# First attention of a small vision tower: decay from a product of cumulative sums, group norm on image rows, last pair read from PSUM

## The chip, the cores and the metric

The kernel runs on one core of one Trainium2 chip. The metric is device time in microseconds (us) of one execution, measured from outside the profiler; lower is better. Engines: PE is TensorE, DVE is VectorE, ACT is ScalarE, POOL is GpSimd, SP is SyncE, which here only issues DMAs.

## The reference

Sixteen images give 38 tokens each (608 tokens, 256 features). Four residual blocks follow: a gated linear attention, an attention whose values and outputs go through experts, a multi-head attention across images with low-rank-adapted weights ("dora"), and a routed MLP. Each begins with a layer norm. The first block is the one that is changed:

```
q = silu(x Wq); k = silu(x Wk); v = x Wv              # 16 heads of 64
log_alpha = -softplus(x Wa + ba)                      # one number per token and head
cum = cumsum(log_alpha over tokens)
decay[i,j] = exp(cum[i] - cum[j]) for j <= i, else 0
o = ((q k^T) * decay) v
o = (o - mean) / sqrt(var + EPS) * gn_w + gn_b        # mean, var over tokens and features of a head, per image
out = (o * sigmoid(x Wg)) Wo
```

## The kernel before

Features lie on partitions, the 608 tokens on the free axis, in two halves (`hf`) of 304. For attention the tokens are cut into groups of three images (114 tokens, four groups) and two images (76 tokens, two groups). Products that need float32 accuracy are made from three fp32r products (`three`, lines 654 to 656): high by high, high by low, low by high. So every weight piece is split into `w_hi` (ACT, L1158) and `w_lo` (POOL, L1881), and every activation likewise.

The first attention goes over eight **pairs** of heads, c = 0 to 7, in a loop of ten or eleven steps that overlaps stages: in step c an engine works on q, k, decay, scores and g of pair c, on `pv0` (weighted values) and the group-norm sums of pair c-1, on the scaling, gate and split of pair c-2, and PE multiplies pair c-3 with `Wo` (`wo`). Values of four pairs (`v0`) are made ahead of pairs 0 and 4. Each engine has one program, in the order in which its code stands; semaphores tie them.

- **PSUM** has eight banks: four for the output sum (`acc`), four as a ring (`ring`). `psum_order` lists all tiles in order; `open_tile` lets PE write a tile only when the tile four places earlier has been read.
- **PE**, step c: q and k products, `decay` (L723 two fp32r products with `after`, L725 a bf16 product that adds the causal mask), `wo(c-3)`, `pv0` (L751), scores (L761), g, `gn` (L769).
- **ACT**: tanh of q and k (L1197), exp of three decay tiles (L1203), copies of `pv0` (L1210), its square (L1215), weight splits `SPLITS0`, tanh of g (L1223), high part of the gated output (L1231).
- **DVE**: silu of q and k (L1483), scale (L1489), sums over tokens for the group norm (L1497, L1499), scores times decay (L1510), gate (L1517), moments (L1524 to L1528), low part (L1534).
- **POOL**: `decay_steps(c+1)` (L1895, eight multiplications of log_alpha by a triangle, high and low), the shift of pair c-2 (L1916), the split (L1881), then the group-norm power on [128, 16] and four small operations (L1924 to L1928).

After pair 7 the steps c = 8, 9 and 10 bring the last pairs through the same path; then `dora` products and squares, the addition of `acc` to `h` (L1547) and layer norm 1 (PE mean L620). In `psum_order` and on PE, DVE and ACT the norm `fro` of the dora weights stands beside layer norm 1.

Of the kernel before, what the change touches and what calls it, by code (L numbers as in the profile page):

```python
# [58 lines left out]
NVEC = 32  # L59

CST = dict(ident=(0, 128), mean=(128, 128), ones=(256, 128), gn_block=(384, 128), after=(512, 128),
           neg_upto=(640, 128), pos_of=(768, S), image_of=(806, 6 * B), iota=(902, CAP), desc=(911, E0),
           position=(919, S))
NCST = 957

CSB = dict(ident=(0, 128), causal_t=(128, 4 * GMAX), causal_t2=(584, 4 * 76), causal=(888, 4 * GMAX),
           causal2=(1344, 4 * 76), same_pos=(1648, 512), other_image=(2160, 128), select=(2288, 4096))
NCSB = 6384


def psum_order():
# [15 lines left out]
    for c in range(C0 + 1):  # L87
        if c < C0:
            if c % 4 == 0:
                for gi in range(6):  # L90
                    add("dve", "v0", c // 4, gi)
            for name in ("q0", "k0"):
                for hf in halves:
                    add("dve", name, c, hf)
            for i in range(3):
                add("act", "decay", c, i)
        if c >= 1:
            for hf in halves:
                add("act", "pv0", c - 1, hf)
        if c < C0:  # L100
            for i in range(4):
                add("dve", "score0", c, i)
            for hf in halves:
                add("act", "g0", c, hf)
        if c >= 1:
            add("dve", "gn", c - 1)
    for w in range(2):
# [3 lines left out]
    add("dve", "fro")  # L111
# [24 lines left out]
    for c in range(-1, C1):  # L136
        for e in range(E0):
# [4 lines left out]
            if c < C1 - 1 and e < E0 - 2:  # L142
                value(E0 * (c + 1) + e + 2)
            if c < C1 - 1 and e == 6:
# [86 lines left out]
SPLITS0 = {0: (), 1: (5,), 2: (), 3: (6,), 4: (7,), 5: (8,), 6: (9, 10), 7: (11,), 8: (12,), 9: (13,)}  # L231
# [6 lines left out]
def build(nc, io):  # L238
    with ExitStack() as ctx:
# [23 lines left out]
        after = sb("after", [128, 128], F32R)  # L263
        kb_even_odd = sb("kb_even_odd", [128, 2, KC])
        half_b = sb("half_b", [128, C0])
        minus_half = sb("minus_half", [128, B])
# [53 lines left out]
        gsq = cut(T)  # L320

# [5 lines left out]
        steps = [by_group(a[:, 2 * T:2 * T + 1216]) for a in (act_hi, act_lo)]  # L327
# [3 lines left out]
        la, la_abs, la_exp, la_ln, la_hi, la_lo = (cut(96, "p (g n) -> p g n", g=6) for _ in range(6))  # L331
        gsum, gmean = cut(32), cut(32)
        gvar, gstd, gtmp = (cut(16) for _ in range(3))
# [3 lines left out]
        junk = gsq[:, 0:D]  # L337
# [17 lines left out]
        chosen = [cut(T) for _ in range(MASKS)]  # L355
# [1720 lines left out]
```

## Time and profile before

| | us |
|---|---|
| median of 3 runs (482.47 to 484.39) | 484.13 |
| the profiled execution's own time | 485.03 |
| its span, first to last instruction | 483.2 |
| PE busy | 414.3 |
| DVE busy | 288.3 |
| ACT busy | 173.0 |
| POOL busy | 137.4 |

The span is 1.8 us shorter than the execution's own time; the rest lies around the instructions. A busy share is an average over all stages, and the first attention takes only the stretch from about 29 to 181 us. In rows of the trace, the bracket at the end tells how long the engine was idle before and what ended it; "ring" is a tile of the PSUM ring.

### The profile page before, as it was taken

Reading aid. Unit: us, or ns where it says so; the run is one execution under the profiler, and the core shown is the slowest. Engines: PE = TensorE matmul, PEld = TensorE weight load, DVE = VectorE, ACT = ScalarE, POOL = GpSimd, SP = SyncE. Lnnn points to the kernel's source line nnn. Section 1 sums busy time; section 2 is a strip of 40 time slices with the busy share of each in tenths; the row PEclk is TensorE's granted clock in tenths of the full one; section 3 lists DMA queues with packets and bytes.
Section 4 is the critical chain, followed back from the end, with each engine's and each line's share of the span. In section 5 each row is a group of like instructions: output and inputs, shape, how many; then the busy total and the mean of one; then the engine's idle time right before and its main releaser. Section 6 shows DMA issues by size and latency. Waiting matters only on the chain.

```text
span 483.2 us, 8610 instructions
## 1 busy us (share of the span) xinstructions
PE 414.3 (86%) x3401; PEld 371.5 (77%) x3401; DVE 288.3 (60%) x547; ACT 173.0 (36%) x361; POOL 137.4 (28%) x151
## 2 busy tenths in 40 slices
PE   6989988989787558999999998999797977579997
PEld 4668877778776446698998998998784664479997
DVE  0484456766585546765896787787754786640111
ACT  1354544145354237453135134225113334103231
POOL 0249898778896732110000000000000120010000
PEclk9979999999899669679999999999898989759997
DMA  8732210100121110163334355273000000004811
GB/s 307 275 88 85 98 45 1 43 1 23 43 68 43 45 43 0 45 194 102 113 105 135 96 166 163 71 239 103 0 1 1 3 4 1 1 0 133 266 39 52
DMA packets 15399, 39.16 MB, mean 81 GB/s; under 512 B 2744, under 2 KB 4280, under 8 KB 15232
## 3 DMA queue, kind: packets, MB, share of 16 engines
q1 hardware_dynamic: 13776, 37.11, 24.2%
q10 hardware_dynamic: 1584, 1.50, 0.9%
q8 instruction: 27, 0.44, 0.4%
q14 instruction: 12, 0.10, 0.1%
HBM read 37.83 MB, written 0.78 MB: 80 GB/s over the span
## 4 chain that ended last, share of the span: by engine, by line
PE 57%; DVE 21%; POOL 10%; issue 8%; ACT 3%; DMA 1%; DVEq 0%; ACTq 0%; POOLq 0%
PE ring L654 7%; PE ring L655 6%; PE ring L656 6%; POOL act_hl L1895 4%; PE ring L1068 3%; PE ring L1057 3%; PE ring L645 3%; PE acc L654 3%; POOL region_x L1924 3%; PE acc L656 3%; PE acc L655 3%; DVE act_hl L1642 3%; PE ring L634 2%; DVE region_x L1517 2%; DVE region_x L1613 2%
## 5 line engine op out<-in xcount | busy, mean ns | idle before, releaser
L654 PE MATMUL ring<-hn_hi,w_hi 128*128 128x304 f32 x256 | 83.2, 325 | 12.7 <-DVE region_x L1510 7.4
L655 PE MATMUL ring<-hn_lo,w_hi 128*128 128x304 f32 x256 | 79.5, 311 | 0.0
L656 PE MATMUL ring<-hn_hi,w_lo 128*128 128x304 f32 x256 | 79.3, 310 | 0.0
L654 PE MATMUL acc<-act_hl,w_hi 128*128 128x304 f32 x160 | 51.8, 324 | 13.3 <-DVE act_hl L1534 10.7
L654 PEld LDWEIGHTS ring<-hn_hi,w_hi 128*128 128x128 f32 x256 | 50.3, 197 | 16.8 <-DVE region_x L1510 8.6
L1943 POOL TENSOR_TENSOR region_x<-region_x 128x320 f32<-128x320 f32 x8 | 5.8, 724 | 180.3 <-DVE region_x L1725 180.3
L655 PE MATMUL acc<-act_hl,w_hi 128*128 128x304 f32 x160 | 50.7, 317 | 0.0
L656 PE MATMUL acc<-act_hl,w_lo 128*128 128x304 f32 x160 | 50.5, 316 | 0.0
L655 PEld LDWEIGHTS ring<-hn_lo,w_hi 128*128 128x128 f32 x256 | 50.3, 196 | 0.1
L656 PEld LDWEIGHTS ring<-hn_hi,w_lo 128*128 128x128 f32 x256 | 50.3, 196 | 0.0
L1881 POOL TENSOR_TENSOR w_lo<-raw,w_hi 128x1024 fp32r<-128x1024 f32 (+1 forms) x16 | 36.5, 2291 | 37.7 <-ACT w_hi L1158 37.6
L1895 POOL TENSOR_TENSOR act_hl<-region_x,cst 114x456 fp32r<-114x456 f32 (+1 forms) x64 | 44.3, 724 | 6.9 <-PE ring L725 6.8
L1642 DVE TENSOR_TENSOR act_hl<-region_x 128x1216 fp32r<-128x1216 f32 x32 | 45.1, 1420 | 0.8 <-PE acc L656 0.5
L654 PEld LDWEIGHTS acc<-act_hl,w_hi 128*128 128x128 f32 x160 | 32.2, 201 | 14.1 <-issue 14.0
L1158 ACT ACTIVATE w_hi<-raw 128x1024 fp32r<-128x1024 f32 (+1 forms) x30 | 29.4, 990 | 10.9 <-PE acc L656 6.2
L656 PEld LDWEIGHTS acc<-act_hl,w_lo 128*128 128x128 f32 x160 | 32.3, 202 | 0.0
L655 PEld LDWEIGHTS acc<-act_hl,w_hi 128*128 128x128 f32 x160 | 32.3, 202 | 0.0
L1924 POOL TENSOR_TENSOR region_x<-region_x,minus_half 128x16 f32<-128x16 f32 x8 | 27.5, 3437 | 9.1 <-DVE region_x L1528 9.1
L1613 DVE COPY_PREDICATED region_x<-region_x,ring 128x304 f32<-128x304 int32 x56 | 26.1, 498 | 6.6 <-PE ring L656 6.4
L1257 ACT ACTIVATE region_x<-region_x 114x456 f32<-114x456 f32 (+1 forms) x16 | 7.3, 458 | 55.2 <-DVE region_x L1584 55.2
L1849 DVE COPY region_x<-ring 128x288 f32<-128x288 f32 x8 | 3.7, 458 | 29.9 <-PE ring L1068 29.9
L1517 DVE SCALAR_TENSOR_TENSOR region_x<-region_x 128x608 f32<-128x608 f32 x8 | 16.9, 2113 | 7.6 <-POOL region_x L1916 7.5
(217 smaller groups left out, 823.2 us busy)
## 6 DMA issues: line engine op xcount, KB each, us to landing
raw<-in_pieces SPq DMA_DIRECT2D x26, 512.0 KB, 3.9
region_x<-onehot_rows SPq DMA_DIRECT2D x56, 152.0 KB, 3.6
region_x<-in_mlp SPq DMA_DIRECT2D x9, 512.0 KB, 4.9
raw<-in_mlp SPq DMA_DIRECT2D x7, 512.0 KB, 4.0
region_x<-in_patches SPq DMA_DIRECT2D x6, 288.0 KB, 5.1
csb<-in_csb SPq DMA_DIRECT2D x1, 1596.0 KB, 14.4
raw<-in_pieces SPq DMA_DIRECT2D x4, 256.0 KB, 2.9
region_x<-in_wlin ACTq DMA_DIRECT2D x6, 128.0 KB, 5.3
```

The lines of the kernel that those rows point to most:

```text
L645: last = mm(p[i][:, 0:HB * NP], wlin[:, fc, mc * 128:(mc + 1) * 128], patches[:, fc, hf * HB * NP:(hf + 1) * HB * NP], start=(fc == 0), st ...
L654: mm(out, w[0][cols_w], x[0][cols_x], start=start, stop=False)
L655: mm(out, w[0][cols_w], x[1][cols_x], start=False, stop=False)
L656: return mm(out, w[1][cols_w], x[0][cols_x], start=False, stop=stop)
L1057: last = mm(p[:, i * n:(i + 1) * n], w_mlp[m % 6][:, at:at + 128], x_in[:, kc, e], start=(kc == 0), stop=(kc == KC - 1))
L1158: A(w_hi[:, n % SPLIT, 0:width], raw[:, n % RAW, 0:width], ACT.Copy).then_inc(hi_done, 1)
L1517: V.scalar_tensor_tensor(osb[l % 2], tanh_g[l % 3], 1.0, osb[l % 2], ALU.add, ALU.mult).then_inc(gn_gated, 1)
L1613: V.copy_predicated(vt[:, half], chosen[j % MASKS][:, half].bitcast(I32), data).then_inc(dve_evac, 1)
L1642: V.tensor_tensor(act_hl[:, :, o:o + T], gout_hl, chosen[i % MASKS].unsqueeze(1).to_broadcast([128, 2, T]), ALU.mult).then_inc(masked, 1)
L1881: G.tensor_tensor(w_lo[:, n % SPLIT, 0:width], raw[:, n % RAW, 0:width], w_hi[:, n % SPLIT, 0:width].bitcast(F32), ALU.subtract).then_inc( ...
L1895: last = G.tensor_tensor(out, take, upto, ALU.mult)
L1924: settle(G.tensor_tensor(gstd, gvar, minus_half[:, :], ALU.pow))
```

## The change

- **Decay and mask.** POOL's `decay_steps` goes. Log_alpha is written twice into `la_twice`; in step 0 PE makes its cumulative sums once for all heads, `cum_t` (heads on partitions) and `cum` (tokens on partitions); ACT keeps the high part, DVE the low part, and unseen positions lie in the same rows, put there by six copies on ACT (`head_sel`, `cum_t`). A decay tile is then one fp32r product per head with a selecting matrix; the other cumulative sum enters as the bias of the exp, one exp per group and head: twelve a step instead of three.
- **Group norm.** `gn` gives sums with images on 16 partitions; moments and power act on [16, 2]; POOL widens the result with two operations on [16, 128] (`widen`); PE spreads it over the partitions (`gn_wide`); DVE makes scale and shift from it with two operations.
- **Order.** PE makes `pv0(c-1)` between q and k; g is made in two halves between the scores.
- **End.** The loop has eight steps. Pair 7 is summed and squared from PSUM in halves, its power is made on ACT by ln and exp, scale and shift of pairs 6 and 7 are on DVE, gate and split of pair 7 in halves.
- **Moved.** The splits of pieces 12 to 14 go behind `project1(0)`; the dora squares and `fro` go into the expert loop (c = 0).

```diff
-            pe.wait_ge(after_set, 1)
...
-                    for i in range(3):
-                        r = GMAX if i < 2 else 76
-                        neg = constb("causal_t" if i < 2 else "causal_t2")
-                        pe.wait_ge(steps_done, 3 * c + i + 1)
                         p = open_tile("decay", c, i)
-                        for x in range(2):
-                            mm(p[0:r, 0:4 * r], after[0:r, 0:r], steps[x][i][0:r, 0:4 * r],
-                               start=(x == 0), stop=False)
-                        mm(p[0:r, 0:4 * r], constb("ident")[0:r, 0:r], neg[0:r, :],
-                           start=False, stop=True).then_inc(tiles_filled, 1)
+                        for hd in (2 * c + i,) if i < 2 else (2 * c, 2 * c + 1):
+                            sel = head_sel[hd // 8][:, hd % 8, 0:r]
+                            if i < 2:
+                                out, tok = p[0:r, 0:4 * r], halves_t[:, :, 0:2 * GMAX]
+                            else:
+                                out, tok = p[0:r, 152 * (hd % 2):152 * (hd % 2) + 152], halves_t[:, :, 2 * GMAX:HT]
+                            last = mm(out.rearrange("p (f t) -> p f t", f=2), sel, tok, start=True, stop=True)
+                        last.then_inc(tiles_filled, 1)
...
+                if c == 0:
+                    pe.wait_ge(la_done, 1)
+                    upto = const("neg_upto")
+                    for hf in range(2):
+                        p = open_tile("cum_t", hf)
+                        for gi, (t0, r) in enumerate(GRP):
+                            if t0 // HT == hf:
+                                o = t0 - hf * HT
+                                last = mm(p[0:64, o:o + r], la_twice[0:r, gi, :], upto[0:r, 0:r], start=True, stop=True)
+                        last.then_inc(tiles_filled, 1)
+                    p = open_tile("cum")
+                    for gi, (_, r) in enumerate(GRP):
+                        last = mm(p[0:r, gi * 16:gi * 16 + 16], upto[0:r, 0:r], la_twice[0:r, gi, 0:16],
+                                  start=True, stop=True)
+                    last.then_inc(tiles_filled, 1)
+                if c >= 2:
+                    widened(c - 2)
...
+            def group_sums(l):
+                pe.wait_ge(gsq_read, l + 1)
+                p = open_tile("gn", l)
+                for x in range(2):
+                    last = mm(p[0:16, 2 * x:2 * x + 2], gsum[:, 16 * x:16 * x + 16], const("gn_head"),
+                              start=True, stop=True)
+                last.then_inc(tiles_filled, 1)
+
+            def widened(l):
+                pe.wait_ge(gwide_done, l + 1)
+                p = open_tile("gn_wide", l)
+                for x in range(2):
+                    last = mm(p[:, 16 * x:16 * x + 16], gwide[0:16, x].rearrange("p h n -> p (h n)"), ident[0:16, 0:16],
+                              start=True, stop=True)
+                last.then_inc(tiles_filled, 1)
...
+            weighted0(C0 - 1)
+            wo(C0 - 3, ((0, 0), (0, 1)))
+            group_sums(C0 - 1)
+            widened(C0 - 2)
+            wo(C0 - 3, ((1, 0), (1, 1))).then_inc(wo_mms, 1)
+            widened(C0 - 1)
...
+            wo(C0 - 2).then_inc(wo_mms, 1)
+            for hf in range(2):
+                wo(C0 - 1, ((0, hf), (1, hf)), ready=hf).then_inc(wo_mms, 1)
...
-                        A(decay[i][0:r, :], bank("decay", c, i)[0:r, 0:4 * r], ACT.Exp).then_inc(act_evac, 1)
+                        for x in range(4):
+                            gi, hd = (x, 2 * c + i) if i < 2 else (4 + x % 2, 2 * c + x // 2)
+                            last = A(decay[i][0:r, x * r:(x + 1) * r], bank("decay", c, i)[0:r, x * r:(x + 1) * r],
+                                     ACT.Exp, bias=cum[0:r, gi, hd:hd + 1])
+                        last.then_inc(act_evac, 1)
...
-            def decay_steps(c):
...
+            def widen(l):
+                if l:
+                    pool.wait_ge(tiles_filled, filled("gn_wide", l - 1))
+                wide = gstd[0:16, :].unsqueeze(2).to_broadcast([16, 2, 64])
+                G.tensor_scalar(gwide[0:16, 0], wide, 1.0, None, ALU.mult)
+                G.tensor_tensor(gwide[0:16, 1], wide, gmean[0:16, 0:2].unsqueeze(2).to_broadcast([16, 2, 64]),
+                                ALU.mult).then_inc(gwide_done, 1)
...
-                    settle(G.tensor_tensor(gstd, gvar, minus_half[:, :], ALU.pow))
-                    settle(G.tensor_scalar(gscale[l % 2], gstd, col("gn_w", l), 0.5, ALU.mult, ALU.mult))
-                    settle(G.tensor_tensor(gtmp, gmean[:, 0:16], gscale[l % 2], ALU.mult))
-                    settle(G.tensor_scalar(gtmp, gtmp, -1.0, None, ALU.mult))
-                    G.tensor_scalar(gshift[l % 2], gtmp, half_b[:, l:l + 1], None, ALU.add).then_inc(gscale_done, 1)
+                    settle(G.tensor_tensor(gstd[0:16, :], gvar[0:16, :], minus_half[0:16, :], ALU.pow))
+                    widen(l)
```

## Rows read from the trace of the kernel before

**Rows 1.** Page, part 1: busy time, share of the span, instructions.
```profile
PE 414.3 (86%) x3401; PEld 371.5 (77%) x3401; DVE 288.3 (60%) x547; ACT 173.0 (36%) x361; POOL 137.4 (28%) x151
```
**Rows 2.** Windows: length, busy us of PE, PEld, DVE, ACT, POOL; PEclk, DMA.
```profile
112.00:125.00 13.00, 9.41 (x90) 8.59 (x89) 8.31 (x11) 5.20 (x11) 12.05 (x15) 1.00 0.00 1
...
176.00:180.00 4.00, 3.10 (x12) 3.03 (x12) 2.08 (x5) 1.79 (x7) 0.00 (x0) 0.50 0.30 112
...
230.00:262.00 32.00, 31.11 (x230) 29.37 (x230) 26.92 (x49) 9.96 (x23) 0.00 (x0) 1.00 0.42 129
```
**Rows 3.** Chain that ended last, the loop's middle: start us, us, what.
```profile
110.12 3.58 POOL region_x L1924
115.15 1.61 POOL act_hl L1895 x2
...
120.95 1.17 POOL region_x L1916
122.12 2.31 POOL w_lo L1881
```
**Rows 4.** Timeline of PE: start us, us, line, shapes, [idle before <-releaser].
```profile
29.09 0.74 PE L654 MATMUL ring<-w_hi,hn_hi 128*114 128x512 f32 x1 [1.07 <-issue]
...
33.99 0.39 PE L654 MATMUL ring<-w_hi,hn_hi 128*114 128x512 f32 x1
...
39.55 0.30 PE L654 MATMUL ring<-hn_hi,w_hi 128*128 128x304 f32 x1
...
42.89 0.58 PE L723 MATMUL ring<-act_hl,after 114*114 114x456 f32 x2
...
44.60 1.82 PE L761 MATMUL ring<-region_x 64*114 64x114 f32 x24
...
53.27 1.52 PE L751 MATMUL ring<-region_x 114*64 114x114 f32 x24
...
158.64 2.10 PE L751 MATMUL ring<-region_x 114*64 114x114 f32 x24
...
176.90 0.59 PE L654 MATMUL acc<-act_hl,w_hi 128*128 128x304 f32 x1 [4.64 <-DVE act_hl L1534]
...
181.27 1.26 PE L620 MATMUL ring<-h,cst 128*128 128x304 f32 x4 [0.99 <-issue]
```
**Rows 5.** Groups of POOL by shape, 28 to 200 us: busy, mean ns.
```profile
L1881 POOL TENSOR_TENSOR w_lo<-raw,w_hi 128x1024 fp32r<-128x1024 f32 x12 | 28.8, 2402 | 25.8 <-ACT w_hi L1158 25.8
...
L1932 POOL TENSOR_TENSOR fro<-fro,exponents 128x2 f32<-128x2 f32 x1 | 0.9, 911 | 0.0
```
**Rows 6.** Groups of ACT by shape, 28 to 200 us.
```profile
L1197 ACT ACTIVATE region_x<-ring 128x304 f32<-128x304 f32 x32 | 13.2, 422 | 18.5 <-PE ring L656 18.1 <-DVE region_x L1483 0.4
L1158 ACT ACTIVATE w_hi<-raw 128x1024 fp32r<-128x1024 f32 x11 | 11.3, 1040 | 0.0
L1203 ACT ACTIVATE region_x<-ring 114x456 f32<-114x456 f32 x16 | 8.8, 551 | 2.8 <-PE ring L725 2.4
```
**Rows 7.** Timeline of ACT: four operations with a scale per partition.
```profile
248.54 1.22 ACT L1270 ACTIVATE region_x<-region_x 114x114 f32<-114x114 f32 x4
```
**Rows 8.** Groups of DVE by shape, 28 to 200 us.
```profile
L1517 DVE SCALAR_TENSOR_TENSOR region_x<-region_x 128x608 f32<-128x608 f32 x8 | 16.9, 2113 | 7.6 <-POOL region_x L1916 7.5
L1483 DVE SCALAR_TENSOR_TENSOR region_x<-region_x,ring 128x304 f32<-128x304 f32 x32 | 14.4, 469 | 10.7 <-ACT region_x L1197 10.6
L1510 DVE SCALAR_TENSOR_TENSOR region_x<-ring,region_x 114x456 f32<-114x456 f32 x16 | 9.3, 623 | 1.7 <-PE ring L761 1.7
...
L1534 DVE TENSOR_TENSOR act_hl<-region_x,act_hl 128x608 fp32r<-128x608 f32 x8 | 6.3, 791 | 1.0 <-ACT act_hl L1231 0.8
...
L1524 DVE COPY region_x<-ring 128x32 f32<-128x32 f32 x8 | 1.5, 183 | 1.2 <-PE ring L769 1.2
```
**Rows 9.** Timeline of DVE: a gate with POOL idle.
```profile
162.76 0.78 DVE L1517 SCALAR_TENSOR_TENSOR region_x<-region_x 128x608 f32<-128x608 f32 x1
```

**Rows 10.** Page, part 6: a DMA issue, count, KB, us to landing.
```profile
csb<-in_csb SPq DMA_DIRECT2D x1, 1596.0 KB, 14.4
```

## What the change should do

> **What bounds the kernel now.** The page's first part would send the reader to PE, busy for 86%, and away from POOL, busy for 28% [rows 1]. Both are averages, so I went on to the windows: in a stretch of 13 us in the middle of the first attention POOL is busy for 12.05 us and PE for 9.41 [rows 2]. The chain of waits says what POOL does there. One round of it runs from the power of one pair to the end of a split: power and four small operations 5.0 us (110.12 to 115.15), decay steps 5.8 (to 120.95), shift 1.2, split 2.3, together 14.3 us [rows 3]. The timeline of PE then gives the stretches: `v0` from 29.09, the first weighted values (`pv0` of pair 0) at 53.27, the last (pair 7) at 158.64, layer norm 1 at 181.27 [rows 4]. So seven pairs take 105.4 us, one of them with the second `v0`, and the end after pair 7 takes 22.6, in which PE waits 4.64 us in one place for the low part of the gated output.
>
> PE's own prices come from the same rows. Twenty-four q and k products take 3.34 us (39.55 to 42.89), 0.139 each; three decay tiles 1.71 (to 44.60); scores 1.8; `pv0` 1.5. Twenty-four `v0` products take 5.56 (33.99 to 39.55), 0.232 each, so a `v0` of 36 is 8.3 [rows 4].
>
> **POOL.** Removed per pair: the decay steps, 5.8, and the four small operations with most of the power, 5.0 to about 0.9, which is what a power on two columns takes [rows 5]. `widen` is new: between nothing and 1.17 for each of its two operations (the shift, with 608 columns, takes that [rows 3]); I take 0.45, since 128 columns are nearer the lower end. PE waits for `widen` ahead of `gn_wide`, with the decay tiles, `wo` and the scores queued behind; but it wants the pair before the last, whose power POOL has done a step earlier. POOL is left with 0.9 + 0.9 + 1.2 + 2.4 = 5.4 us a pair and drops out as the bound. What is late next must be found by laying out a pair; below, 0 is where its q products start.
>
> **A pair on PE.** q to 1.67, `pv0` to 3.1, k to 4.8, `gn_wide` (two small products, 0.2) to 5.0. Decay: 1,216 columns instead of 3 x 1,216; four tiles of 304 columns at 0.139 are 0.56, against 1.71. Then `wo` 1.67, scores 1.8, g 1.67, `gn` 0.15. The sum is 10.9.
>
> **A pair on ACT.** Twelve exps take the place of three of 0.55 [rows 6]. Their price is unknown; the nearest row has the same shape and a scale per partition, 1.22 for four, 0.305 each [rows 7]. The upper bound is 0.55, as if width cost nothing to spare; lower than 0.305 nothing in the rows goes at this width. I take 0.305: 3.66 a pair, 2.0 more than before. The last tanh of k ends at 5.3 (k's end and 0.42 [rows 6]), so the exps run from 5.4 to 9.1. PE hides them only in part: the small scores need the ring place of the third decay tile, read at 9.1. With `wo` in between (c from 3 on) PE reaches that point at 10.0 by itself, with 0.7 of short waits before it, and ends the pair at 11.7. Without `wo` (c = 1, 2) it waits, and then two scores (0.6), half of g (0.83) and `gn` follow: 10.6 and 10.9.
>
> **The split.** In steps 4, 5 and 6 ACT splits, behind the exps, the piece that the next pair's q needs: 9.1 + 1.04 [rows 6] + 2.4 on POOL [rows 5] = 12.5. This closes a ring from q to q, so these three steps take 12.5. In step 3 the second `v0` covers it, in step 7 nothing is wanted at once.
>
> **DVE.** A pair holds about 8.5 us: four silus and three wide operations (0.47 and 0.79 [rows 8]), four scores (0.62, less for the small), two sums, small ones of 0.18. The gate takes 2.11 on average and 0.78 where POOL is idle [rows 8, 9]: behind a split it still ends when the split does. Then the low part of pair c-2 ends 2.1 us into the next step. Behind it in DVE's queue stands the silu of q, whose place PE wants for k at 3.1. That fits, by about half a microsecond.
>
> **Step 0.** The cumulative sums are new and lie on the path: 12 fp32 products, priced like the 12 of `pv0` at 1.45, then a half's copy on ACT and its low part on DVE, then the decay tiles. PE's wait for `after` goes, so `v0` starts 1.07 earlier [rows 4]. q and k end at 41.9; the sums at 43.3; exps from 44.5 to 48.2; small scores and half of g 1.45; step 1 starts at 49.7 and `pv0` of pair 0 at 51.3, 2.0 earlier than before. Bounds: if the sums cost nothing, 2 us less; at twice the price, 1.5 more. The six copies on ACT before the softplus (four of 912 columns and two of 304, about 4.4 us by the 1.04 for 1,024 [rows 6]) end as DVE brings it its input, and the wait for `csb` ahead of them costs nothing: SP issues that load among its first DMAs, and it lands 14.4 us later [rows 10], while PE is still in the patches.
>
> **The end.** From `pv0` of pair 7: DVE finishes pairs 5 and 6 at 1.8, sums and squares in halves to 4.1, moments to 5.3, pair 6 scaled, shifted and gated to 8.2 (0.79 each [rows 8]), pair 7 scaled and shifted to 10.2, low part of pair 6 at 11.0. ACT's ln and exp, `widen` and `gn_wide` of pair 7 end by 7.1, hidden behind pair 6 on DVE; without that cover they would cost 1.8. Then 18 products of `wo` and one half's addition to `h` (0.93) stand before layer norm 1. PE has hardly worked for five microseconds by then, and before the change the last `wo`, after the same kind of wait, ran at a granted clock of 0.50, the 1.2 GHz level [rows 2], 12 products in some 3.1 us. At that price: 11.0 + 4.6 + 0.9 = 16.5 instead of 22.6. At 2.4 GHz it would be 2.3 less.
>
> **Moved work.** The dora squares (some 2.4 us of ACT) go into a stage where ACT is busy for 10 of 32 us [rows 2]; uncovered they would cost that much. The splits of pieces 12 to 14 leave step 8 and 9 and the layer norm; value pieces are wanted one expert later, and POOL has nothing else there. `fro` costs DVE 0.3 in a loop that PE fills. I set these at 0, with 0 to 3 as the bound. The loads behind these splits on SP's queue wait as much longer, with two pieces still in hand.
>
> **The sum.** Steps 1, 2, 3: 10.6 + 10.9 + 11.7. Steps 4, 5, 6: 37.5 and the second `v0`, 8.3. From `pv0` of pair 6 to that of pair 7 only 11.7 - 1.7 = 10.0, since `pv0` moves forward in the step. Together 89.0 instead of 105.4: -16.4. With the start, -2.0, and the end, 16.5 - 22.6 = -6.1, this is -24.5. The profiled execution took 485.03, so 460.5; the median of the runs is 0.9 lower, so 459.6. A layout forgets small waits, so I add 1.4, about 2% of the loop: **461**.
>
> **Rivals.**
> (a) *DVE becomes the bound.* Operations with two inputs in SBUF are held by POOL, as the gate's two durations show; the low part, 0.79 on average beside a power of 3.4, speaks against holding by every operation [rows 8]. If it is held behind power and `widen` too (1.8), it ends 3.5 to 4 into the next step, and k waits 0.85 in steps 2, 3 and 7 and 1.3 in steps 4 to 6: +6.5, **467**. Chance 0.16. The Trainium skill (SBUF — State Buffer, "Who interferes with whom") says that a VectorE instruction with two SBUF inputs contends with a GpSimd instruction that reads SBUF, for the whole of it; by that rule the low part would be held and this rival's time would come. Of the rows here the gate agrees with the rule and the low part does not.
> (b) *Better than laid out.* The end runs at 2.4 GHz (-2.3), and the ring through the split is shorter than 11.7 because ACT comes to its exps earlier (three times -0.8): **456**. For it: fewer stalls in front of the last products. Against: PE's idle time there does not vanish. 0.16.
> (c) *Slower: ScalarE's exps.* If a narrow exp costs what the wide one does, 0.55, each step gains 2.9 us, all of it behind the exps: eight times that is 23.5, **484**, no change; from 0.57 on it is slower. Only the 0.305 of the same shape speaks on it, and against it [rows 7]. 0.04, and 0.02 for the same number within 0.5%.
> (d) *The gain hides elsewhere*, in a low clock after the new end or in the experts: +8, **469**. 0.07.
>
> **Numbers.** My layout has 0.55, its own range 457 to 465. The range reaches from 454, under (b), to 469, over (a) and (d). A measurement of this kernel tells about 0.5%, 2.4 us, from no change. Faster 0.94, within 0.5% 0.02, slower 0.04.
>
> **What would show it.** Right: POOL's busy time between 29 us and layer norm 1 halved; exps of 114 columns near 0.3; starts of `pv0` some 11 to 12.5 us apart; PE's waits at steps 5, 6, 7 released by the split on POOL; layer norm 1 near 157 us and 16 to 17 us after the last `pv0`; the stages after it of unchanged length. Wrong: PE waiting for DVE at k, exps over 0.4, pairs 14 us apart, or stages after 157 us that got longer.

## The result and the profile after

The changed kernel takes 471.36 us (median of four runs, 469.07 to 472.93), the kernel before beside it 484.19: a ratio of 0.9723, 95% interval 0.9698 to 0.9749, so 2.8% faster. The forecast was 461 with a range of 454 to 469. Direction right, gain about half of what I worked out, and the time outside the range.

The profiled execution took 472.93 us with a span of 471.1, 12.10 less than the one before. Part 1 of the page:

```profile
PE 420.9 (89%) x3433; PEld 373.4 (79%) x3433; DVE 284.6 (60%) x577; ACT 189.5 (40%) x442; POOL 68.5 (15%) x67
```

And the windows view over the stretch that [rows 2] shows of before (length, busy us of PE, PEld, DVE, ACT, POOL, then the granted clock):

```profile
112.00:125.00 13.00, 12.94 (x113) 11.34 (x112) 8.49 (x19) 8.79 (x24) 5.19 (x5) 1.00 0.15 42
```

POOL's total has halved [rows 1], and in the middle of the loop POOL went from 12.05 us of 13 to 5.19 while PE went from 9.41 to 12.94 [rows 2]. POOL was the bound and is not any more; PE has no idle time left there. The views of waits say the same of the whole loop, from the first `pv0` to the last: PE waited 15.9 us in all before the change and 0.6 after it, while its busy time hardly moved (89.44 and 90.32 us). The two largest waits of before (total us, times, longest us):

```profile
PE ring L654 <- DVE region_x L1510: 7.4, 7, 1.8
PE ring L654 <- POOL w_lo L1881: 5.0, 3, 2.6
```

The first goes back to POOL too: in DVE's queue the scores (L1510) stand behind the scale (L1489), which waited 9.6 us for POOL's last small operation in that stretch. That part of the forecast held. The marks of the first weighted values (`pv0`), of layer norm 1 and of the first attention of the value stage (`pv1`) say where the rest went; each stretch ends at the first row of the line named.

| stretch | before | forecast | changed | off |
|---|---|---|---|---|
| to `pv0` of pair 0 | 53.27 | 51.3 | 54.67 | +3.4 |
| to `pv0` of pair 7 (the loop) | 105.37 | 89.0 | 91.17 | +2.2 |
| to layer norm 1 (the end) | 22.63 | 16.5 | 18.29 | +1.8 |
| to `pv1` of pair 0 (norm, gate, value stage) | 45.13 | 45.13 | 46.74 | +1.6 |
| to `pv1` of pair 1 (first pass over the experts) | 35.23 | 35.23 | 38.47 | +3.2 |
| rest | 223.40 | 223.40 | 223.59 | +0.2 |
| own time | 485.03 | 460.5 | 472.93 | +12.4 |

So no single term failed: five did, all to the same side, and two of the five lie in stages for which I had put down no change. Each in its rows. These marks are of one execution each; a second profile of the changed kernel, among the experiments, moves the first by 0.8 us and the fourth by 2.6.

**Start and end.** Timeline of PE, the rows that answer to [rows 4]:

```profile
28.50 0.75 PE L675 MATMUL ring<-w_hi,hn_hi 128*114 128x512 f32 x1
...
42.52 1.26 PE L779 MATMUL ring<-cst,region_x 114*64 114x114 f32 x12
43.72 1.25 PE L783 MATMUL ring<-region_x,cst 114*114 114x16 f32 x12
44.84 0.78 PE L803 MATMUL ring<-cum_t,act_hl 105*114 105x456 f32 x4
45.55 2.51 PE L813 MATMUL ring<-region_x 64*114 64x114 f32 x16
47.99 0.62 PE L675 MATMUL ring<-hn_hi,w_hi 128*128 128x304 f32 x1
...
54.67 1.52 PE L730 MATMUL ring<-region_x 114*64 114x114 f32 x24
...
145.84 1.52 PE L730 MATMUL ring<-region_x 114*64 114x114 f32 x24
...
153.68 1.03 PE L747 MATMUL ring<-cst,region_x 16*128 16x16 f32 x4 [1.47 <-POOL region_x L2088]
154.56 3.76 PE L831 MATMUL ring<-region_x 8*128 8x256 f32 x8
158.24 0.62 PE L675 MATMUL acc<-act_hl,w_hi 128*128 128x304 f32 x1
...
164.13 1.26 PE L641 MATMUL ring<-h,cst 128*128 128x304 f32 x4 [0.17 <-issue]
```

The rows from 42.52 to 44.84 are the cumulative sums (L779, L783) and the decay tiles (L803). PE works from there to 54.67 without a pause, yet the products of g, 0.139 us apart elsewhere, come 0.254 apart (47.99 and after). The windows view of these six microseconds shows why:

```profile
47.00:53.00 6.00, 6.00 (x30) 5.36 (x30) 1.59 (x4) 2.12 (x8) 0.00 (x0) 0.50 0.02 4
```

PE busy for 6.00 us of 6, at a granted clock of 0.50, the 1.2 GHz level. Before the change the clock was 1.00 throughout that part. At the end, pair 7's `gn_wide` waits 1.47 us for POOL's widening (L2088), the four DoRA products follow (L831, 3.76 us), and the last output projections begin right behind them at 158.24. DVE waits for that `gn_wide` as well:

```profile
154.82 0.23 DVE L1676 TENSOR_SCALAR region_x<-ring,half_w 128x16 f32<-128x16 f32 x1 [0.54 <-PE ring L747]
```

The first operation of this widening took 0.99 us on POOL beside DVE's scale of pair 6, that of pair 6 0.53.

**One pair of the loop.** The same view, from `pv0` of pair 4 to that of pair 5 (pairs count from 0); the rows left out are products of the same kind:

```profile
109.95 1.52 PE L730 MATMUL ring<-region_x 114*64 114x114 f32 x24
111.40 0.41 PE L675 MATMUL ring<-hn_hi,w_hi 128*128 128x304 f32 x1
...
113.26 0.61 PE L747 MATMUL ring<-cst,region_x 16*128 16x16 f32 x4
113.81 0.98 PE L803 MATMUL ring<-cum_t,act_hl 105*114 105x456 f32 x4
114.62 0.34 PE L675 MATMUL acc<-act_hl,w_hi 128*128 128x304 f32 x1
...
116.43 1.55 PE L813 MATMUL ring<-region_x 64*114 64x114 f32 x16
117.90 0.41 PE L675 MATMUL ring<-hn_hi,w_hi 128*128 128x304 f32 x1
...
118.94 0.51 PE L813 MATMUL ring<-region_x 64*76 64x76 f32 x8
119.37 0.41 PE L675 MATMUL ring<-hn_hi,w_hi 128*128 128x304 f32 x1
...
120.41 0.25 PE L739 MATMUL ring<-cst,region_x 128*16 128x2 f32 x4
120.72 0.41 PE L675 MATMUL ring<-hn_hi,w_hi 128*128 128x304 f32 x1
...
122.58 1.52 PE L730 MATMUL ring<-region_x 114*64 114x114 f32 x24
```

From start to start: `pv0` 1.45, k 1.86, `gn_wide` 0.55, decay 0.81, `wo` 1.81, big scores 1.47, half of g 1.04, small scores 0.43, half of g 1.04, `gn` 0.31, q 1.86. Together 12.63, with nothing waited for: for the whole loop the view of waits has one line.

```profile
PE ring L813 <- DVE region_x L1611: 0.6, 1, 0.6
```

ACT's exps and POOL's widening, by shape (count, then busy us and mean ns), with the twelve exps of pair 0 as the timeline of ACT has them:

```profile
45.37 2.90 ACT L1297 ACTIVATE region_x<-ring,region_x 114x114 f32<-114x114 f32 x12 [1.13 <-DVE region_x L1621]
...
L1297 ACT ACTIVATE region_x<-ring,region_x 114x114 f32<-114x114 f32 x64 | 16.7, 373 | 4.2 <-DVE region_x L1611 3.1 <-DVE region_x L1621 1.1
...
L2087 POOL TENSOR_SCALAR region_x<-region_x 16x128 f32<-16x128 f32 x8 | 4.7, 586 | 3.6 <-ACT region_x L1332 3.0
L2088 POOL TENSOR_TENSOR region_x<-region_x 16x128 f32<-16x128 f32 x8 | 3.4, 431 | 0.0
```

A single exp of 114 columns is 0.373 us long, but each starts before the one ahead of it has ended, so twelve (eight of 114 columns, four of 76) take 2.90 us, 0.24 each. My 0.305 was such a price, four in 1.22 [rows 7], so the exps came out cheaper than laid out: 2.9 us a pair instead of 3.66. The two widening operations took 0.59 and 0.43 (0.45 each).

**Value stage.** Timeline of DVE, and of POOL in the same stretch:

```profile
189.72 0.16 DVE L1783 TENSOR_TENSOR region_x<-region_x 76x2 f32<-76x2 f32 x1
...
190.33 2.26 DVE L1783 TENSOR_TENSOR region_x<-region_x 76x2 f32<-76x2 f32 x1
```

```profile
190.23 2.35 POOL L2076 TENSOR_TENSOR w_lo<-raw,w_hi 128x1024 fp32r<-128x1024 f32 x1 [3.77 <-ACT w_hi L1224]
```

The same product of [76x2] takes 0.16 us at 189.72 and 2.26 at 190.33, while POOL subtracts weight piece 15. Before the change it ran at 207.33, 0.02 us ahead of that subtraction, and took 0.16. Now it comes 0.10 behind. PE then waits 2.5 us, for a ring place that DVE's next operation sets free.

**First pass over the experts.** Chain that ended last (start us, us, what):

```profile
225.32 0.50 ACT region_x L1398 x2
...
226.39 0.64 ACT w_hi L1224
...
233.57 0.50 ACT region_x L1398 x2
...
234.94 0.94 ACT region_x L1373 x3
...
247.19 0.25 PE acc L675
```

L1398 are the DoRA squares, which the change moved here. Both pairs of them stand in the chain, ahead of a weight split (226.39) and of the softmax weights (234.94, L1373). At 244.22 PE's transposes (L908) come, which waited for these weights; the view of waits has

```profile
PE ring L908 <- ACT region_x L1373: 2.1, 1, 2.1
```

The output products then run 0.25 apart at 247.19: the granted clock was 0.50 from about 245 to 248, behind that wait.

### The profile page after: what moved, and what is told of

Its sections match the earlier page's. It is cut to its first block, busy times and chain, and to the rows that moved or that the text cites. A ratio compares the mean times of both kernels' runs of the same rounds, so it can differ in the third digit from the quotient of the medians.

```text
span 471.1 us, 8693 instructions
## 1 busy us (share of the span) xinstructions
PE 420.9 (89%) x3433; PEld 373.4 (79%) x3433; DVE 284.6 (60%) x577; ACT 189.5 (40%) x442; POOL 68.5 (15%) x67
## 4 chain that ended last, share of the span: by engine, by line
PE 64%; DVE 18%; issue 8%; ACT 7%; POOL 2%; DMA 1%; DVEq 0%; ACTq 0%
PE ring L675 9%; PE ring L676 7%; PE ring L677 7%; PE ring L1133 3%; PE ring L1122 3%; PE ring L666 3%; DVE act_hl L1830 3%; PE acc L675 3%; PE acc L676 3%; PE acc L677 3%; PE ring L813 2%; PE ring L655 2%; PE ring L730 2%; DVE region_x L1801 2%; PE ring L1152 2%
## 5 line engine op out<-in xcount | busy, mean ns | idle before, releaser
L675 PE MATMUL ring<-hn_hi,w_hi 128*128 128x304 f32 x256 | 84.7, 331 | 3.1 <-DVE region_x L1801 2.5
L675 PE MATMUL acc<-act_hl,w_hi 128*128 128x304 f32 x160 | 50.5, 316 | 3.6 <-DVE act_hl L1830 2.7
L676 PE MATMUL acc<-act_hl,w_hi 128*128 128x304 f32 x160 | 49.5, 310 | 0.0
L677 PE MATMUL acc<-act_hl,w_lo 128*128 128x304 f32 x160 | 49.2, 307 | 0.0
L675 PEld LDWEIGHTS acc<-act_hl,w_hi 128*128 128x128 f32 x160 | 31.4, 196 | 4.6 <-issue 4.5
L677 PEld LDWEIGHTS acc<-act_hl,w_lo 128*128 128x128 f32 x160 | 31.2, 195 | 0.0
L676 PEld LDWEIGHTS acc<-act_hl,w_hi 128*128 128x128 f32 x160 | 31.2, 195 | 0.0
L1611 DVE SCALAR_TENSOR_TENSOR region_x<-region_x,ring 128x304 f32<-128x304 f32 x32 | 14.8, 469 | 22.6 <-ACT region_x L1265 22.6
L1297 ACT ACTIVATE region_x<-ring,region_x 114x114 f32<-114x114 f32 (+1 forms) x96 | 23.2, 366 | 4.2 <-DVE region_x L1611 3.1
L1654 DVE SCALAR_TENSOR_TENSOR region_x<-ring,region_x 114x456 f32<-114x456 f32 (+1 forms) x32 | 13.8, 467 | 12.6 <-PE ring L813 8.5
```

The costliest lines, as they stand in the source:

```text
L675: mm(out, w[0][cols_w], x[0][cols_x], start=start, stop=False)
L676: mm(out, w[0][cols_w], x[1][cols_x], start=False, stop=False)
L677: return mm(out, w[1][cols_w], x[0][cols_x], start=False, stop=stop)
L1297: last = A(decay[i][0:r, x * r:(x + 1) * r], bank("decay", c, i)[0:r, x * r:(x + 1) * r], ACT.Exp, bias=cum[0:r, gi, hd:hd + 1])
L1611: V.scalar_tensor_tensor(dst[:, hf * HT:(hf + 1) * HT], tanh_qk[i], 1.0, bank(name, c, hf)[:, 0:HT], ALU.add, ALU.mult).then_inc(dve_evac, 1)
```

## The experiments

Eleven runs were made. The marks of each, with the stretches as above; the second line is the changed kernel once more, unedited.

| version | start | loop | end | to `pv1` 0 | first pass |
|---|---|---|---|---|---|
| changed | 54.67 | 91.17 | 18.29 | 46.74 | 38.47 |
| the same again | 53.86 | 91.10 | 18.22 | 44.12 | 38.40 |
| squares moved | 54.13 | 91.19 | 18.30 | 46.74 | 35.22 |
| piece 15 later | 54.78 | 91.13 | 18.32 | 43.65 | 38.47 |
| sums between q and k | 51.99 | 91.14 | 18.23 | 46.76 | 38.47 |
| DoRA products later | 53.34 | 91.14 | 17.46 | 49.14 | 38.43 |
| three wide exps | 51.05 | 90.74 | 17.03 | 46.53 | 38.42 |
| scores together | 54.66 | 91.68 | 18.29 | 45.56 | 38.42 |
| spare work on POOL | 53.84 | 96.38 | 26.68 | 45.62 | 38.40 |
| narrow products added | 53.99 | 92.59 | 18.12 | 45.59 | 36.87 |
| three edits | 51.41 | 91.21 | 18.20 | 41.80 | 35.25 |
| four edits | 51.86 | 91.16 | 17.81 | 42.05 | 35.24 |

**The squares moved.**

```diff
-                    if c == 0 and e in (1, 3):
+                    if c < 0 and e in (4, 5):
+                        w = e - 4
                         for kc in range(KC):
...
```

> The changed kernel with one edit: ScalarE squares the DoRA weights in the value stage (step -1, experts 4 and 5), where it idles, and no longer in the first pass over the experts. Theory (the squares, 2 x 1.07 us ahead of weight splits and softmax weights, are on the path there and cost what the trace of the changed kernel loses in that pass, 3.2 us): the first pass becomes 2 to 3.5 us shorter and the value stage no longer, own time 468 to 471 against 472.9, some 3 us below. Rival (the squares are hidden, and the pass is longer because of the weight pieces split later): the loss stays, within 0.5 us of the changed kernel.

Measured: 467.49 us, ratio 0.9649 (0.9615 to 0.9684). The first pass takes 35.22 us, 3.25 less and what it took before the change (35.23); the stage that got the squares is as long as it was (46.74). PE's wait for ACT in that pass shrinks to this line of the view of waits:

```profile
PE ring L908 <- ACT region_x L1373: 0.7, 1, 0.7
```

The loss in the first pass comes with the squares, all of it; the later splits have no part in it. The theory held, and "hidden" was wrong: some 2.1 us of work cost 3.25. About half of that is the clock that fell behind the wait. The version with narrow products added, below, has the squares where the changed kernel has them and the same wait of 2.1 us, but its clock stayed at 1.00 there, and its first pass takes 36.87: 1.6 more than without the squares, and 1.6 less than with the fall.

**Piece 15 later.**

```diff
+            pool.wait_ge(scale1_done, 4)
             split(15)
```

> The changed kernel with one edit: GpSimd starts the subtraction of weight piece 15 only when VectorE has finished the four softmax scale products of the first head pair. Theory (VectorE's 76x2 product, 2.26 us instead of 0.16 us, is held by that subtraction on GpSimd): the product returns to 0.15 to 0.25 us, TensorE's wait of 2.48 us at 193 shrinks below 1 us, and the stage ends 1.6 to 2.5 us earlier. Rival (GpSimd is not what holds it): the product stays above 1 us. Second rival (the product is quick but the subtraction, later by 0.3 us, is waited for): less than 0.5 us gained.

Measured: 468.61 us, 0.9663 (0.9627 to 0.9698). The product, in DVE's timeline, is short again; the subtraction begins at 190.66, 0.43 us later:

```profile
190.23 0.16 DVE L1783 TENSOR_TENSOR region_x<-region_x 76x2 f32<-76x2 f32 x1
```

PE's 2.5 us wait is gone, and the stretch to `pv1` is 43.65 instead of 46.74. Part of such a difference can be the clock's: the unedited kernel's second profile has 44.12 there, with a product of 1.94 us, and its stretches at half clock lie elsewhere (186 to 192.5, in the first 180 to 186.5 and 194 to 197). From the transposed one-hot tiles (the last fixed mark ahead of the product) to `pv1`, the two unedited profiles have 25.73 and 25.27, this version 22.84, so the hold costs 2.4 to 2.9. The theory held, with a gain a little above its range. The Trainium skill (SBUF — State Buffer, "Who interferes with whom") has VectorE and GpSimd share one pair of SBUF ports as an exclusive lock; this product agrees with it. The low part of the gated output, 0.79 us on average here as before [rows 8], still does not, though in five of its six times a power on POOL was running when it began.

**The sums between q and k.** The three sets of products, their copies on ACT and low parts on DVE move ahead of k; shown is the order of the PSUM tiles, which the code of the three engines follows:

```diff
+        if c == 0:
+            for hf in halves:
+                add("dve", "cum_t", hf)
+            add("dve", "cum")
         if 1 <= c <= C0:
...
             for hf in halves:
                 add("dve", "k0", c, hf)
-        if c == 0:
-            for hf in halves:
-                add("dve", "cum_t", hf)
-            add("dve", "cum")
```

> The changed kernel with one edit: the products that make the cumulative sums stand between the q and the k products of the first pair instead of behind k, so that the decay and score products do not follow them directly. Theory (the fall of TensorE's clock to 0.50 from 47 to 53 us comes from the run of narrow products: the cumulative sums, decays and scores one behind the other): the clock stays at 1.0 through the scores and gates of pair 0 and the first weighted product starts 3 to 3.7 us earlier (51 to 51.7 instead of 54.67). Rival (the clock falls for another reason, at that time or at those score products): 0.50 again for some 6 us, start unchanged within 0.5 us.

Measured: 468.79 us, 0.9678 (0.9645 to 0.9711). The six microseconds in the windows view:

```profile
47.00:53.00 6.00, 6.00 (x63) 5.46 (x63) 2.65 (x6) 3.19 (x11) 0.00 (x0) 1.00 0.02 4
```

Clock 1.00, 63 products in place of 30, `pv0` of pair 0 at 51.99: 2.7 us earlier than in the first profile of the changed kernel, 1.9 than in the second, and less than the 3 to 3.7 expected: PE now waits 0.56 us ahead of the scores for DVE's work on k. Narrow products as the cause seemed shown, so the next version put them back without use.

**Narrow products added.** On top of the last edit, the 24 products once more, behind k, into a PSUM bank that is free there:

```diff
+                if c == 0:
+                    for gi, (_, r) in enumerate(GRP):
+                        mm(acc[0][0][0:64, 0:r], la_twice[0:r, gi, :], upto[0:r, 0:r], start=True, stop=True)
...
```

> The kernel with the cumulative sums between q and k, and 24 products of their shapes made a second time, for nothing, between k and the decay products of the first pair, where the changed kernel has them. Theory (narrow products in front of the decays and scores bring TensorE's clock down): 0.50 for some 6 us again, and the first weighted product starts at 56.5 to 58 (52.0 of that kernel, 2.4 of added products, 2 to 3.5 for the clock). Rival (what lowered the clock was something else in that stretch, which the edit took away): the clock stays at 1.00 and the start is 54.4.

Measured: 474.35 us, 0.9796 (0.9764 to 0.9828), and the clock stays up:

```profile
47.00:53.00 6.00, 6.00 (x51) 5.35 (x50) 1.89 (x4) 3.75 (x14) 0.00 (x0) 1.00 0.02 5
```

The start is 53.99, that is 51.99 and the added products. The loop is 1.4 us longer than the other versions', all of it in one step, where the clock fell to 0.50 from 71.2 to 74.6, again with PE busy without a gap (3.40 us of 3.40); the stretch behind `pv1` of pair 1, which the table leaves out, is 226.23 us to the last instruction, 222.02 with the sums moved alone. So the clock fell in this version too, later; whether the added products have to do with that, no run shows. My theory of the cause fell: narrow products in front of decays and scores do not by themselves lower the clock there. What stands is the association. Of eight profiles with the sums behind k (the two unedited ones, squares, piece 15, DoRA, wide exps, scores, spare work) seven show 0.50 in that place (the one with DoRA later for half as long), of four with the sums between q and k none. Why, and why one of eight escaped, stays open.

**Three wide exps.**

```diff
-                        for x in range(4):
-                            gi, hd = (x, 2 * c + i) if i < 2 else (4 + x % 2, 2 * c + x // 2)
-                            last = A(decay[i][0:r, x * r:(x + 1) * r], ..., ACT.Exp, bias=cum[0:r, gi, hd:hd + 1])
+                        last = A(decay[i][0:r, :], bank("decay", c, i)[0:r, 0:4 * r], ACT.Exp)
```

> The changed kernel with three wide exps per pair, without bias, in the place of twelve narrow ones (leaves out the row-wise cumulative sum, so the decays are not the reference's). Theory (TensorE bounds the loop, 12.6 us of products a pair, and ScalarE's 12 exps are hidden): from the first weighted product of pair 0 to that of pair 7 91 us as in the changed kernel, within 1 us; ScalarE's busy time there about 14 us lower. Rival (as the prediction laid it out, the exps and the split behind them set steps 4 to 6, and the small scores wait for the third decay tile): 2 us less in each of at least three steps, 83 to 86 us.

Measured: 468.18 us, 0.9641 (0.9606 to 0.9676). The loop is 90.74 us, 0.4 less, though ACT is busy for 45.99 us of 91 instead of 56.62. So the exps do not set the loop. ACT's saving is 10.6 us and not the 14 expected, since twelve exps in a row take 2.90 us and three wide ones 1.29:

```profile
45.21 1.29 ACT L1295 ACTIVATE region_x<-ring 114x456 f32<-114x456 f32 x3 [1.13 <-DVE region_x L1618]
```

This profile is also the one without the fall of the clock in the start: same products in the same order, and `pv0` of pair 0 at 51.05. The gain of this version lies there and in the end (17.03), not in the loop.

**Scores together.**

```diff
+                    for hf in range(2):
+                        project2(("g0", c, hf), w, 512)
...
-                        project2(("g0", c, small), w, 512)
```

> The changed kernel with one edit: all four score tiles of a pair stand ahead of both halves of g, as in the kernel before, instead of two tiles, half of g, two tiles, half of g. Theory (each change between fp32r and fp32 products costs TensorE 0.1 to 0.25 us, and two of them go): 0.2 to 0.4 us less a pair, the loop 1.5 to 3 us shorter than 91.2. Rival (the half of g in between covers ScalarE's twelve exps, for whose third tile the last score tile's ring place waits): TensorE waits 0.5 to 1.5 us for ScalarE ahead of the last score tiles, and the loop is 2 to 8 us longer.

Measured: 471.30 us, 0.9740 (0.9705 to 0.9775), as the changed kernel. Waits of PE in the loop:

```profile
PE ring L675 <- POOL w_lo L2077: 0.9, 3, 0.3
PE ring L813 <- ACT region_x L1298: 0.6, 2, 0.3
```

From 55 to 146 us PE is busy for 88.48 us instead of 90.15: 1.7 us over seven pairs, 0.24 a pair, for two changes between fp32r and fp32 products. The two steps in which nothing new is waited for are shorter by as much, that with the second `v0` (20.61 us instead of 20.90) and the last (10.40 instead of 10.63). Each expectation came true in part: the changes cost that, but what is saved is waited for, and the loop, at 91.68, is neither the 1.5 us shorter of the theory nor the 2 us longer of the rival. Since shapes change along with types, no run separates the two. The line on `w_lo` is new: PE waits three times for POOL's split, and steps 4 to 6 take 12.63 us as before.

**Spare work on POOL.**

```diff
                     widen(l)
+                    for _ in range(6):
+                        settle(G.tensor_tensor(spare[:, :], spare[:, :], spare[:, :], ALU.mult))
```

> The changed kernel with six spare multiplications of 128x608 (two SBUF inputs, about 1.2 us each) added on GpSimd behind the widening of every pair, on data that nobody reads: GpSimd's work a pair is again about what it was before the change (11.4 us, 13.8 with a split). Theory (TensorE bounds the loop at 12.6 us a pair and GpSimd has room up to that): pairs without a split stay within 0.5 us, pairs with one become up to 1.5 us longer, the loop 92 to 97 us instead of 91.2. Rival (the prediction's (a): VectorE's operations with two SBUF inputs are held by GpSimd's): gate, scale and low part take 1.5 to 3 us instead of 0.8 to 1.3, and the loop is 100 us or more.

Measured: 485.80 us, 1.0027 (1.0008 to 1.0047), the whole gain gone. POOL is busy for 70.98 us of 91 (33.44 without it). The loop is 96.38, inside the theory's 92 to 97: from `pv0` to `pv0`, four of its seven steps keep their length within 0.5 us (10.55, 11.67, 12.62, 10.63), three grow (21.59, 15.15 and 14.17, where the changed kernel has 20.90, 12.63 and 12.62). Of the 4.1 us in the last two, PE waits 2.6 for the split; the rest falls where the granted clock is 0.50 behind the first of these waits (124.4 to 127.8). The larger part of the whole loss the theory had not foreseen. PE's waits from the loop to layer norm 1:

```profile
PE ring L748 <- POOL region_x L2091: 5.4, 1, 5.4
PE acc L676 <- DVE act_hl L1671: 4.3, 1, 4.3
PE ring L676 <- POOL w_lo L2079: 2.6, 2, 2.1
```

The end takes 26.68 us instead of 18.29, 5.4 of it in one wait for pair 7's widening, which stands behind six spare operations, and 4.3 in one for a low part of DVE's. That is this version's own and not before's; the equality with the time before is a coincidence of sizes. On the rival: DVE's gate averages 2.11 us instead of 1.22, the scale 1.14 instead of 0.79, the low part 0.79 as ever, and in the loop PE waits 1.2 us for DVE in all. DVE is held, but does not bound the loop.

**DoRA products later.** The four products go behind the gate's, DVE's additions behind `split_norm(1)`; `psum_order` follows.

```diff
             widened(C0 - 1)
-            pe.wait_ge(loaded["lora"], 16)
-            for w in range(2):
...
             last.then_inc(tiles_filled, 1)
+            pe.wait_ge(loaded["lora"], 16)
+            for w in range(2):
...
             pe.wait_ge(hn_lo_done, 4)
```

> The changed kernel with one edit: the four DoRA products and VectorE's four additions to the weights stand behind the gate product of the next stage instead of ahead of the last two output projections. Theory (at the low clock the products' 3.76 us stand ahead of output projection 6, whose operand is ready 0.6 us earlier, and of 7): the first mean of the norm comes 1 to 2 us earlier than 164.1, and the moved work costs less than 1 us behind the gate, so 0.5 to 1.5 us gained in all. Rival (VectorE's chain to the last low part sets the end, and the additions now delay the gating that follows): 0 or up to 1.4 us lost.

Measured: 474.73 us, 0.9802 (0.9765 to 0.9839), slower than the changed kernel. The end is 0.8 us shorter (17.46), less than the 1 to 2 expected, the products are no cheaper behind the gate, and what follows suffers:

```profile
168.49 2.35 PE L837 MATMUL ring<-small_w,hn 128*114 128x64 f32 x24 [2.21 <-DVE hn L1518]
170.77 3.77 PE L844 MATMUL ring<-region_x 8*128 8x256 f32 x8
...
174.90 0.46 PE L676 MATMUL ring<-hn_lo,w_hi 128*128 128x304 f32 x1
175.15 0.46 PE L677 MATMUL ring<-hn_hi,w_lo 128*128 128x304 f32 x1
```

They take 3.77 us again, at half clock, and the q and k products of the value stage then run 0.25 apart, where the changed kernel has them at 0.14. The stretch to `pv1` grows by 2.4, and by 5.0 against the second unedited profile. Neither theory had a low clock behind the gate.

**Three edits, and four.** Squares, piece 15 and sums together, then with the first DoRA product and its addition put into PE's wait ahead of pair 7's widening:

```diff
-            widened(C0 - 1)
             pe.wait_ge(loaded["lora"], 16)
             for w in range(2):
                 for kc in range(KC):
                     p = open_tile("dora", w, kc)
...
+                    if w + kc == 0:
+                        widened(C0 - 1)
```

> The changed kernel with three edits together: DoRA squares in the value stage, weight piece 15 subtracted on GpSimd behind the softmax scale products, cumulative sums between q and k. Theory (three separate places on the path, worth 3.25, 2.9 and 2.7 us by the marks of their own traces): the gains add up, 8.9 us below the changed kernel, median 461 to 463, ratio to the kernel before 0.952 to 0.957. Rival (what one wins, another wait takes back, the squares above all, which now stand in the stage that piece 15 shortens): 465 to 467.

> The version with three edits (squares, piece 15, cumulative sums) and a fourth: the first of the four DoRA products and its addition stand ahead of the widening of pair 7, where TensorE waits 1.47 us, so that the other three end before the low part of pair 6 is ready. Theory (behind gate this work cost more than it gave, but ahead of output projection 6 it holds it back by 0.6 us at the low clock): from the first weighted product of pair 7 to the first mean 17.4 to 17.7 instead of 18.2 us, median 461 to 461.5 against 461.75. Rival (widening of pair 7 comes later by what the product takes, and VectorE's chain with it): 0 to 0.7 us longer.

Measured: 461.75 us (461.33 to 462.37), 0.9545 (0.9525 to 0.9566) with three; 461.91, 0.9553 (0.9530 to 0.9577) with four. The three gains add up: 9.6 us below the changed kernel (9.2 below its second run), against 8.9 expected. By the table the value stage gave most, 4.9 us, more than piece 15 alone; the clock has a part in that, with a mean of 0.96 there and 0.89 in the changed kernel. The fourth edit shortens the end by 0.4 us (17.81 against 18.20), less than the 0.5 to 0.8 expected, and does not show in the time. The version with three edits beats both kernels, the one before by 22 us.

**The changed kernel again.**

> The changed kernel unedited, once more, for the level that the edited versions are held against and for what its clock does in the start. Theory: median 469.5 to 472.5, ratio to the kernel before 0.970 to 0.975, executions 4 us apart, granted clock 0.50 for some 6 us before the first weighted product at 54 to 55. Rival (the fall of the clock there is chance, seen in one execution): clock 1.00 there and the start at 51 to 51.7.

Measured: 470.94 us (468.38 to 473.06), 0.9735 (0.9704 to 0.9765). The clock fell in the start again, from 46.0 to 52.5, and `pv0` of pair 0 came at 53.86. Six executions lie up to 4.7 us apart, with mean clocks of 0.920 to 0.928; four of the version with three edits lie 1.0 apart, at 0.938 to 0.941, but six of that with four edits lie 4.3 apart, at 0.931 to 0.945.

## Why the prediction was wrong

**POOL drops out as the bound: right.** The windows show it, and so do PE's waits in the loop, 15.9 us before and 0.6 after, which cover the 14.2 us won. The spare work shows that POOL's busy time alone is worth something: put back, it costs the loop 5.2 of the 14.2, part of that in clock. The other 9 are not shown by an edit; I put them down to PE and DVE no longer waiting for what POOL makes, since nobody reads the spare work.

**Moved work at 0, and the stages behind it unchanged: wrong, and the largest miss (+4.8 of 12.4).** I gave the moved work bounds of 0 to 3 and took 0, because ACT is busy for 10 of 32 us in the expert loop [rows 2]. A busy share over 32 us does not say whether ACT's next result is waited for. It is: in the first pass the splits and softmax weights that ACT makes are on the chain, and the squares stand ahead of them in its queue (+3.2, undone by one edit; about half of it the clock). The other 1.6 lies in the value stage, into which three weight splits were moved: what it lost there is the hold of DVE's product by the split that follows them, 2.4 to 2.9 by itself. How much of it shows depends on the execution, since the second profile of the same kernel, held for 1.94, needs a microsecond less for that stretch than the kernel before. Together these terms passed the bound of 3 that I had given. I had named such a hold as a rival, but only for the loop; that the subtraction of piece 15 and DVE's small product would meet, 0.12 us from where they stood before, I did not look at.

**The start: step 0 was laid out nearly right, at a clock it did not get (+3.4).** The sums took 2.3 us instead of 1.45 (L779 and L783 to L803), within the bound given, and PE did not wait for the exps as I had it. The version that happened to keep its clock starts at 51.05, where I had said 51.3, but its wide exps end earlier; there is no profile with twelve exps, the sums behind k and the full clock. The fall to 0.50 from 47 to about 53.8 is the term that is missing. Nothing in the rows of before announced it, and the added products did not reproduce it. Moving the sums avoids it, for 1.9 to 2.7 us.

**The loop: the total 2.2 off, the mechanism another.** I had PE at 10.9 us a pair, and steps 4 to 6 at 12.5 by the ring through exps and split. The steps are 12.63 each, and PE fills them. So the miss lies mostly where PE's own sum counted: 0.9 in step 3, 0.6 in the last, 0.3 in step 2 and only 0.4 in steps 4 to 6. Some 0.9 us of the 1.7 that my sum lacked I put down to the changes between fp32r and fp32 products (k, `wo`, g and q are 1.86, 1.81, 2.08 and 1.86 where twelve products at 0.139 make 1.67), the rest `gn_wide`, decay and `gn` (0.55, 0.81 and 0.31 for 0.2, 0.56 and 0.15). The wide exps show that the ring is not the bound (0.4 us), the joined scores that it stands right behind: with 0.24 us less on PE the split is waited for, and the step stays. My 12.5 for it was thus near; what it cost was hidden by a bound I had put 1.7 us too low.

**The end: +1.8, three small terms.** The low part of pair 6 ends at 157.6, 0.8 later than laid out, of which DVE waits 0.54 for pair 7's `gn_wide`, which I had as covered; the DoRA products hold `wo` another 0.6, which I had left out of the end (moving them away gave 0.8); 0.4 is in the products and the addition. The low clock of 0.50 there was in the sum and came.

**The rivals.** (a) and (c) did not happen: PE waits 0.6 us for DVE in the whole loop, and an exp adds 0.24, not 0.55. (d), the gain hidden elsewhere with 8 us, was the nearest by its number, and I had given it 0.07; only 4.8 of the 12.4 lie in the stages that it means. The hand allowance of 1.4 us went the right way and was too small.

## What to carry to other kernels

Work that is moved into a stage where its engine idles is free only if nothing on the chain stands behind it in that engine's queue: look for what the stage waits for last, not for the busy share. When a bound falls away, price the next engine's sum with its switches and its small products, since that sum is then the time: here 10.9 became 12.6. And a stage that is shifted by a few tenths meets other work on another engine; a pair of operations that just missed each other before is worth a look for each shared resource.

## What was not expected of the hardware

- TensorE's granted clock fell to 0.50 while it was busy without a gap (6.00 of 6 us, and 3.00 of the 3 us before), in seven of eight profiles with one order of the products and at that place in none of four with another; one of these four shows such a fall 20 us later (3.40 of 3.40 us).
- With two changes fewer between fp32r and fp32 products in a pair, TensorE was busy 0.24 us less (1.7 us over seven pairs).
- A VectorE product of 76x2 elements took 2.26 us instead of 0.16 when it started 0.10 us behind a GpSimd subtraction of 128x1024.
- Activations that follow one another overlap: an exp of 114x114 with a bias per partition is 0.37 us long, yet twelve took 2.90 us, 0.24 each. Three wide ones for the same elements took 1.29.
- Within a version, the executions with the higher mean granted clock were mostly the shorter ones: with the squares moved, 463.55 us at 0.934 and 469.46 at 0.926.
